# Regrouping the attention step so that ScalarE and VectorE take one head's tiles in runs of four

## The chip, the cores and the metric

The kernel runs on one core of a Trainium2 chip. The metric is the device time of one execution in microseconds; the time before is the median of three runs, 1446.75 us (1446.09 to 1447.6). Engines are named as in the profile: PE (TensorE), DVE (VectorE), ACT (ScalarE), POOL (GpSimd), SP (SyncE, which issues nearly all transfers).

## The reference, cut to what matters

One transformer layer over a batch of 2 sequences of 512 tokens, width 512, all in float32: attention with 32 heads of 128, then a gated feed-forward layer with low-rank additions.

```python
q, k, v = (x @ W + b for W, b in ((Wq, bq), (Wk, bk), (Wv, bv)))   # (2, 512, 4096)
q, k = rms_norm(q, gq), rms_norm(k, gk)                             # over all 4096
attn = softmax(q_h @ k_h.T / sqrt(128))                             # per batch and head, 512 x 512
x1 = layernorm(x + concat(attn @ v_h) @ Wo + bo)
out = layernorm(x1 + ffn(x1))
```

## The kernel before

The work goes in stages: the projections to q and k (to about 325 us), then for each batch `b` an attention loop over 32 heads followed by the product with Wo, then the feed-forward part. A float32 product is made of three matmuls on a high and a low part of each operand (`mm3`). Only the attention loops are changed. Each engine has a program of its own; inside an engine the order is the order of the source, between engines it is set by semaphores.

For a head `h` with tokens in four tiles `c` of 128 rows the chain of work is:

- SP loads k and q of the head (`load_k`, `load_q` in `next_qk`, buffers `e = h % 2`); ACT makes their high parts (L842, L845), POOL the low part of k (`k_low`, L672), DVE the low part of q (`q_low`, L1467).
- PE `scores(h, e, c)`: 3 matmuls for each c into one of four banks, shared by all heads.
- DVE `scale_scores` (L1503) copies a bank scaled into `slots` and takes the row maximum; POOL `neg_maxima` (L684) makes its negative; ACT `exps` (L975) takes the exponential in place with its row sum; DVE `invert_sums` (L1511, L1514) inverts two sums at a time.
- ACT `p_high` (L984) writes the high float16 part of the probabilities into `pieces[e]`, DVE `p_low` (L1520) the low part; SP `transpose_p` (L433) sends half of `pieces[e]` (two c) through a transposing transfer to `pT[e]`.
- PE `weighted(h, pair, e, j)`: 12 matmuls with v; ACT `store_o` (L996) takes the result out.

Values are made for a pair of heads: DVE `next_wv` casts the weights (L1188), POOL `wv_low` (L689) makes their low part, PE `values(half, c)` makes 12 matmuls of 256 columns (L1949, L1950, L1954), twice in each step, ACT `v_high` (L990) and DVE `v_low` (L1526) split the two banks.

A `head_step` of head h (two to a loop turn, even e = 0 and odd e = 1; a pair) works on three heads. On PE it is `scores(h + 2)`, `weighted(h)`, `values`. On DVE and ACT the tiles of head h + 1 and head h + 2 are interleaved: DVE goes scale(h+2,0), low(h+1,2), scale(h+2,1), low(h+1,3), scale(h+2,2), scale(h+2,3), q_low(h+3), invert(h+2,0), low(h+2,0), low(h+2,1), invert(h+2,1); ACT goes high(h+1,2), high(h+1,3), exp(h+2,0), exp(h+2,1), the high parts of k and q of head h+3, exp(h+2,2), high(h+2,0), exp(h+2,3), high(h+2,1), store(h). So p_high of a tile can come right after the inversion that needs the exponential just before it. SP issues one half of a transpose, the loads, then the other half. POOL does `wv_low` among the four `neg_maxima`, then `k_low(h+3)`. The last steps of a batch (`head_step(HEADS - 4 ...)` on) also split the first four heads for the product with Wo (`oT_high`, `oT_low`) and multiply them early (`first_heads`, `early_head`); then `merge_four(1)` starts.

## Time and profile before

| | us |
|---|---|
| median of 3 runs | 1446.75 |
| the profiled execution's own time | 1447.48 |
| its span, first to last instruction | 1445.6 |
| PE, DVE, ACT, POOL busy | 1273.5, 1023.6, 923.8, 323.1 |
| mean granted TensorE clock | 0.97 |

The 1.9 us between span and time lie outside the instructions. Busy time of PE counts overlapping, pipelined matmuls once; PEld is the weight load beside them. A row of the timeline gives start, duration, engine, line, operation, and in brackets the idle time before it with what ended it. On ACT and DVE one instruction's recorded duration overlaps the next one's start, so the price of an instruction in a row of such instructions is read from start to start.

### The profile page before, as it was taken

Reading aid. Unit: us, or ns where it says so; the run is one execution under the profiler, and the core shown is the slowest. Engines: PE = TensorE matmul, PEld = TensorE weight load, DVE = VectorE, ACT = ScalarE, POOL = GpSimd, SP = SyncE. Lnnn points to the kernel's source line nnn. Section 1 sums busy time; section 2 is a strip of 40 time slices with the busy share of each in tenths; the row PEclk is TensorE's granted clock in tenths of the full one; section 3 lists DMA queues with packets and bytes.
Section 4 is the critical chain, followed back from the end, with each engine's and each line's share of the span. In section 5 each row is a group of like instructions: output and inputs, shape, how many; then the busy total and the mean of one; then the engine's idle time right before and its main releaser. Section 6 shows DMA issues by size and latency. Waiting matters only on the chain.

```text
span 1445.6 us, 22291 instructions
## 1 busy us (share of the span) xinstructions
PE 1273.5 (88%) x6134; PEld 987.9 (68%) x6134; DVE 1023.6 (71%) x2305; ACT 923.8 (64%) x1717; POOL 323.1 (22%) x444
## 2 busy tenths in 40 slices
PE   9999999997787877877999777878787799999998
PEld 7888888885565655555787555655565578888886
DVE  7888888887777777778456877777777746555424
ACT  6877777767777777777345777777777634432322
POOL 0000000013333333333201333333333210022212
PEclk9999999999999999998999899999999899999999
DMA  5666755547677676766622786767767553412002
GB/s 197 213 199 207 231 186 195 202 163 178 147 169 165 154 170 147 176 159 132 197 88 88 159 200 146 177 154 160 164 146 174 124 161 129 156 38 64 12 0 88
DMA packets 371141, 217.21 MB, mean 150 GB/s; under 512 B 275264, under 2 KB 322064, under 8 KB 371104
## 3 DMA queue, kind: packets, MB, share of 16 engines
q1 hardware_dynamic: 370496, 215.19, 56.4%
q0 software_dynamic: 320, 1.05, 0.2%
q10 hardware_dynamic: 288, 0.52, 0.1%
q8 instruction: 18, 0.29, 0.1%
q14 instruction: 19, 0.16, 0.0%
HBM read 111.86 MB, written 37.75 MB: 103 GB/s over the span
## 4 chain that ended last, share of the span: by engine, by line
PE 46%; issue 33%; POOL 12%; DVE 5%; ACT 2%; POOLq 1%; DMA 1%; SPq 0%; ACTq 0%; DVEq 0%
PE bank L1777 8%; PE bank L1779 8%; PE bank L1778 8%; PE bank L1834 6%; PE bank L1835 6%; PE bank L1836 6%; POOL neg_max L684 6%; POOL w_lo L689 4%; POOL qk_lo L672 3%; DVE pieces L1520 1%; ACT slots L975 1%; DMA xraw<-xT 1%; POOLq L683 1%; DVE qk_lo L1467 0%; DVE xc_lo L1294 0%
## 5 line engine op out<-in xcount | busy, mean ns | idle before, releaser
L975 ACT ACTIVATE slots<-slots,neg_max,rq 128x512 f32<-128x512 f32 x256 | 206.5, 807 | 119.2 <-POOL neg_max L684 119.2
L1520 DVE SCALAR_TENSOR_TENSOR pieces<-slots,inv_sum,pieces 128x512 f16<-128x512 f32 x256 | 226.7, 887 | 77.9 <-ACT pieces L984 77.4
L984 ACT ACTIVATE pieces<-slots,inv_sum 128x512 f16<-128x512 f32 x256 | 176.7, 714 | 64.6 <-DVE inv_sum L1514 64.6
L1777 PE MATMUL bank<-qk_hi 128*128 128x512 f32 x256 | 117.4, 459 | 90.0 <-DVE qk_lo L1467 89.8
L672 POOL TENSOR_TENSOR qk_lo<-kbuf,qk_hi 128x512 fp32r<-128x512 f32 x64 | 84.1, 1314 | 390.0 <-ACT qk_hi L845 381.4
L1503 DVE CUSTOM_DVE_ANT_0 slots<-bank,rk_rows 128x512 f32<-128x512 f32 x256 | 171.1, 685 | 0.0
L684 POOL TENSOR_TENSOR neg_max<-row_max,neg_rq 128x1 f32<-128x1 f32 x256 | 91.2, 357 | 295.1 <-DVE row_max L1503 291.4
L1949 PE MATMUL bank<-w_hi,xT_hi 128*128 128x256 f32 x512 | 139.4, 305 | 0.0
L1777 PEld LDWEIGHTS bank<-qk_hi 128*128 128x128 f32 x256 | 54.0, 211 | 110.1 <-issue 99.8
L1950 PE MATMUL bank<-w_hi,xT_lo 128*128 128x256 f32 x512 | 127.8, 282 | 0.0
L689 POOL TENSOR_TENSOR w_lo<-w_stage,w_hi 128x512 fp32r<-128x512 f32 x64 | 85.4, 1336 | 181.7 <-DVE w_hi L1188 181.7
L1834 PE MATMUL bank<-xc_hi,ws_hi 128*128 128x512 f32 x310 | 121.8, 393 | 0.8 <-ACT c_out L817 0.8
L1835 PE MATMUL bank<-xc_lo,ws_hi 128*128 128x512 f32 x310 | 120.6, 389 | 0.0
L1836 PE MATMUL bank<-xc_hi,ws_lo 128*128 128x512 f32 x310 | 120.6, 389 | 0.0
L1467 DVE SCALAR_TENSOR_TENSOR qk_lo<-qbuf,gqk,qk_hi 128x512 fp32r<-128x512 f32 x64 | 74.0, 1157 | 59.3 <-ACT qk_hi L842 59.3
L1777 PE MATMUL bank<-pT_even,v_hi 128*128 128x512 f16 x128 | 51.5, 402 | 69.5 <-DVE v_lo L1526 58.9
L1779 PE MATMUL bank<-qk_hi,qk_lo 128*128 128x512 f32 x256 | 109.9, 429 | 0.0
L1778 PE MATMUL bank<-qk_lo,qk_hi 128*128 128x512 f32 x256 | 109.7, 429 | 0.0
L1357 DVE TENSOR_TENSOR acc<-acc,slots 128x512 f32<-128x512 f32 x124 | 85.3, 690 | 28.6 <-ACT slots L836 28.4
L1949 PEld LDWEIGHTS bank<-w_hi,xT_hi 128*128 128x128 f32 x512 | 97.7, 191 | 7.4 <-issue 0.3
L1950 PEld LDWEIGHTS bank<-w_hi,xT_lo 128*128 128x128 f32 x512 | 97.7, 191 | 1.7
L1777 PEld LDWEIGHTS bank<-pT_even,v_hi 128*128 128x128 f16 x128 | 12.7, 99 | 106.3 <-DVE v_lo L1526 73.5
(229 smaller groups left out, 3239.0 us busy)
## 6 DMA issues: line engine op xcount, KB each, us to landing
kq_scratch<-c_out SPq DMA_DIRECT2D x128, 256.0 KB, 2.6
w_stage<-wv SPq DMA_DIRECT2D x48, 512.0 KB, 4.6
kbuf<-kq_scratch SPq DMA_DIRECT2D x64, 256.0 KB, 3.8
qbuf<-kq_scratch SPq DMA_DIRECT2D x64, 256.0 KB, 3.4
w_stage<-wo SPq DMA_DIRECT2D x32, 512.0 KB, 3.4
ws_stage<-wq SPq DMA_DIRECT2D x16, 512.0 KB, 4.4
ws_stage<-wk SPq DMA_DIRECT2D x15, 512.0 KB, 3.9
gu_stage<-gate_w SPq DMA_DIRECT2D x5, 512.0 KB, 4.1
```

Source lines behind the costliest of these rows:

```text
L684: nc.gpsimd.tensor_tensor(neg_max[:, s:s + 1], row_max[:, s:s + 1], neg_rq[:, TC * of + c:TC * of + c + 1], ALU.mult).then_inc(max_ready, 1)
L975: nc.scalar.activation(slots[:, s, :], slots[:, s, :], ACT.Exp, bias=neg_max[:, s:s + 1], scale=rq[:, TC * of + c:TC * of + c + 1], accum_ ...
L984: nc.scalar.activation(pieces[e][:, c, 0:S], slots[:, s, :], ACT.Copy, scale=inv_sum[:, s:s + 1])\
L1520: nc.vector.scalar_tensor_tensor(pieces[e][:, c, S:2 * S], slots[:, s, :], inv_sum[:, s:s + 1], pieces[e][:, c, 0:S], ALU.mult, ALU.subtra ...
L1777: nc.tensor.matmul(dst, a[0], b_[0], start=first, stop=False)
L1778: nc.tensor.matmul(dst, a[0], b_[1], start=False, stop=False)
L1779: return nc.tensor.matmul(dst, a[1], b_[0], start=False, stop=last)
L1834: nc.tensor.matmul(dst, a[0], hi[:, k, :], start=first and k == 0, stop=False, skip_group_check=True)
L1835: nc.tensor.matmul(dst, a[0], lo[:, k, :], start=False, stop=False, skip_group_check=True)
L1836: last = nc.tensor.matmul(dst, a[1], hi[:, k, :], start=False, stop=k == 1, skip_group_check=True)
L1949: nc.tensor.matmul(dst, xT_hi[:, k, at:at + P], w_hi[0][:, k, :], start=k == 0, stop=False)
L1950: nc.tensor.matmul(dst, xT_lo[:, k, at:at + P], w_hi[0][:, k, :], start=False, stop=False)
```

## The change

DVE and ACT take the four tiles of one head in one run. In step h DVE does v_low (first half, even steps), the four `scale_scores` of h+2, v_low (second half), the four `p_low` of h+1, `q_low` of h+4, in odd steps `next_wv` for the next pair, then both `invert_sums` of h+2. ACT does `store_o` of h-1 first, v_high, the four `p_high` of h+1, the high parts of k and q of h+4, then the four `exps` of h+2, and in odd steps v_high for the next pair. POOL does `k_low(h+3)` ahead of the `neg_maxima`, with a new wait for the first scores of h+2, and `wv_low` at the end of odd steps. PE does `scores(h+2)`, `values`, `weighted(h)`. SP issues both halves of the transpose of h+1 after the loads. The first steps and the last ones of each batch are regrouped alike. No arithmetic is added or taken away.

```diff
--- before.py
+++ after.py
@@ -544,18 +544,17 @@
                     load_k(b, hh, e)
                     sp.wait_ge(q_ready, h0 + hh - 1)
                     load_q(b, hh, e)
-                transpose_p(h0, 0, 0)
+                for half in range(2):
+                    transpose_p(h0, 0, half)
                 next_qk(4, 0)
-                transpose_p(h0, 0, 1)
-                transpose_p(h0 + 1, 1, 0)
                 def step_loads(hh, e, p=None, more=True):
-                    transpose_p(h0 + hh + 1, 1 - e, 1)
                     if p is not None:
                         load_w(0, use0(b, "attend") + 2 + p, wv_v[:, :, bass.ds(p * W2 + 2 * W2, W2)])
                     if more:
                         next_qk(hh + 5, 1 - e)
-                    transpose_p(h0 + hh + 2, e, 0)
+                    for half in range(2):
+                        transpose_p(h0 + hh + 1, 1 - e, half)
                 def pair_loads(p):
                     step_loads(2 * p, 0, p)
...
@@ -702,21 +699,25 @@
                 for c in range(TC):
                     neg_maxima(h0 + 1, 1, c)
+                def wv_lows(use):
+                    for part in range(2):
+                        wv_low(use, part)
+
                 def step(hh, e, use=None, more=True):
+                    if more:
+                        pool.wait_ge(s_done, TC * (h0 + hh + 2) + 1)
+                        k_low(h0 + hh + 3, 1 - e)
                     for c in range(TC):
-                        if use is not None and c < 2:
-                            wv_low(use, c)
                         neg_maxima(h0 + hh + 2, e, c)
-                    if more:
-                        k_low(h0 + hh + 3, 1 - e)
+                    if use is not None:
+                        wv_lows(use)
+                wv_lows(use0(b, "attend") + 1)
                 with pool.Fori(0, PAIRS - 2) as p:
-                    step(2 * p, 0, use0(b, "attend") + p + 1)
-                    step(2 * p + 1, 1)
-                step(HEADS - 4, 0, use0(b, "attend") + PAIRS - 1)
-                step(HEADS - 3, 1, None, False)
-                for part in range(2):
-                    wv_low(use0(b, "merge"), part)
+                    step(2 * p, 0)
+                    step(2 * p + 1, 1, use0(b, "attend") + p + 2)
+                step(HEADS - 4, 0)
+                step(HEADS - 3, 1, use0(b, "merge"), False)
                 for e in range(2):
                     pool.wait_ge(pT_in[e], 32 * PAIRS * (b + 1))
                 if b == NB - 1:
@@ -1024,57 +1025,49 @@
                     act.wait_ge(s_done, TC * (h0 + hh - 1))
                     qk_high(hh, e, 0, pair)
                     qk_high(hh, e, 1, pair)
-                p_high(h0, 0, 0)
-                p_high(h0, 0, 1)
+                def p_highs(h, e):
+                    for c in range(TC):
+                        p_high(h, e, c)
                 next_qk(2, 0, PAIRS * b + 1)
-                exps(h0 + 1, 1, 0)
-                exps(h0 + 1, 1, 1)
-                p_high(h0, 0, 2)
-                p_high(h0, 0, 3)
-                exps(h0 + 1, 1, 2)
-                p_high(h0 + 1, 1, 0)
-                exps(h0 + 1, 1, 3)
-                p_high(h0 + 1, 1, 1)
+                p_highs(h0, 0)
+                for c in range(TC):
+                    exps(h0 + 1, 1, c)
+                next_qk(3, 1, PAIRS * b + 1)
                 v_high(PAIRS * b, 0)
                 def oT_high(hh, m, early=False):
                     nc.scalar.activation(oT_buffers(m, early)[0], os[:, hh, :], ACT.Copy).then_inc(oT_hi_ready, 1)
-                def head_step(hh, e, pair, more=True, next_heads=True, early=None):
+                def head_step(hh, e, pair, first=False, more=True, next_heads=True, early=None):
                     h = h0 + hh
+                    if not first:
+                        store_o(h - 1, 1 - e, hh - 1)
                     if e == 0:
                         v_high(pair, 1)
-                    p_high(h + 1, 1 - e, 2)
-                    p_high(h + 1, 1 - e, 3)
-                    if more:
-                        exps(h + 2, e, 0)
+                    p_highs(h + 1, 1 - e)
+                    if next_heads:
+                        next_qk(hh + 4, e, pair + 2)
                     if early is not None:
                         oT_high(early, early, True)
+                        oT_high(early + 1, early + 1, True)
                     if more:
-                        exps(h + 2, e, 1)
-                    if next_heads:
-                        next_qk(hh + 3, 1 - e, pair + 1 + e)
-                    if more:
-                        exps(h + 2, e, 2)
-                        p_high(h + 2, e, 0)
-                        exps(h + 2, e, 3)
-                    if early is not None:
-                        oT_high(early + 1, early + 1, True)
-                    if e and more:
-                        act.wait_ge(pT_used, TC * h + 4)
-                        v_high(pair + 1, 0)
-                    if more:
-                        p_high(h + 2, e, 1)
-                    store_o(h, e, hh)
-
...
@@ -1527,24 +1520,22 @@
                         v_lo[:, rows, :], bank[5 + half][:, :].rearrange("p (c n) -> p c n", c=2), v_scale[:, 0:1],
                         v_hi[:, rows, :], ALU.mult, ALU.subtract).then_inc(v_ready, 1)
+                def p_lows(h, e):
+                    for c in range(TC):
+                        p_low(h, e, c)
+
                 def first_pieces():
                     h1 = h0 + 1
-                    invert_sums(h0, 0, 0)
-                    invert_sums(h0, 0, 1)
-                    scale_scores(h1, 1, 0)
-                    p_low(h0, 0, 0)
-                    p_low(h0, 0, 1)
-                    scale_scores(h1, 1, 1)
+                    for half in range(2):
+                        invert_sums(h0, 0, half)
                     q_low(h0 + 2, 2, 0)
-                    scale_scores(h1, 1, 2)
-                    scale_scores(h1, 1, 3)
-                    p_low(h0, 0, 2)
-                    p_low(h0, 0, 3)
+                    for c in range(TC):
+                        scale_scores(h1, 1, c)
+                    p_lows(h0, 0)
+                    next_wv(use0(b, "attend") + 1, PAIRS * b)
                     invert_sums(h1, 1, 0)
-                    p_low(h1, 1, 0)
-                    p_low(h1, 1, 1)
-                    v_low(PAIRS * b, 0)
+                    q_low(h0 + 3, 3, 1)
                     invert_sums(h1, 1, 1)
                 def v_scales():
@@ -1597,39 +1588,29 @@
                 def head_step(hh, e, pair, use=None, more=True, next_q=True, between=()):
                     h = h0 + hh
-                    if use is not None:
-                        next_wv(use, pair)
+                    if e == 0:
+                        v_low(pair, 0)
                     if more:
-                        scale_scores(h + 2, e, 0)
+                        for c in range(TC):
+                            scale_scores(h + 2, e, c)
                     if e == 0:
                         v_low(pair, 1)
-                    p_low(h + 1, 1 - e, 2)
-                    if more:
-                        scale_scores(h + 2, e, 1)
-                    p_low(h + 1, 1 - e, 3)
+                    p_lows(h + 1, 1 - e)
                     for work in between[0:1]:
                         work()
-                    if more:
-                        scale_scores(h + 2, e, 2)
-                        scale_scores(h + 2, e, 3)
                     if next_q:
-                        q_low(h + 3, hh + 3, 1 - e)
-                    if more:
-                        invert_sums(h + 2, e, 0)
-                        p_low(h + 2, e, 0)
+                        q_low(h + 4, hh + 4, e)
+                    if use is not None:
+                        next_wv(use, pair + 1)
                     for work in between[1:2]:
                         work()
-                    if e and more:
-                        v_low(pair + 1, 0)
                     if more:
-                        p_low(h + 2, e, 1)
-                        invert_sums(h + 2, e, 1)
-                    for work in between[2:3]:
-                        work()
+                        for half in range(2):
+                            invert_sums(h + 2, e, half)
                 def pair_steps(p, odd=()):
-                    head_step(2 * p, 0, PAIRS * b + p, use0(b, "attend") + 1 + p)
-                    head_step(2 * p + 1, 1, PAIRS * b + p, between=odd)
+                    head_step(2 * p, 0, PAIRS * b + p)
+                    head_step(2 * p + 1, 1, PAIRS * b + p, use0(b, "attend") + 2 + p, between=odd)
...
@@ -2006,12 +1987,12 @@
                     if more:
                         for c in range(TC):
                             scores(h + 2, e, c)
+                    for work in fillers:
+                        work()
                     for j in range(TC):
                         if e == 0 and j % 2 == 0:
                             pe.wait_ge(v_ready, 2 * pair + j // 2 + 1)
                         weighted(h, pair, e, j)
-                    for work in fillers:
-                        work()
                 with pe.Fori(0, PAIRS - 1) as p:
                     for e in range(2):
@@ -2047,18 +2028,19 @@
                 def first_heads():
                     pe.wait_ge(w_ready[0], use0(b, "merge") + 1)
-                    pe.wait_ge(v_ready, 2 * PAIRS * (b + 1))
-                    for c in range(TC):
-                        if c == 2:
-                            pe.wait_ge(s_free, TC * HEADS * (b + 1) + 4)
+                    pe.wait_ge(s_free, TC * HEADS * (b + 1) + 4)
+                    for c in (2, 3, 0, 1):
+                        if c == 0:
+                            pe.wait_ge(v_ready, 2 * PAIRS * (b + 1))
                         first_two(c)
                 def early_head(m):
                     pe.wait_ge(w_ready[1], use1(b, "merge") + 1)
                     for c in range(TC):
                         merge_part(m, m, c, early=True)
-                head_step(h0 + HEADS - 2, 0, False, PAIRS * (b + 1) - 1, (first_heads, lambda: early_head(2)))
-                head_step(h0 + HEADS - 1, 1, False, PAIRS * (b + 1) - 1, (lambda: early_head(3),))
+                head_step(h0 + HEADS - 2, 0, False, PAIRS * (b + 1) - 1, (first_heads,))
+                head_step(h0 + HEADS - 1, 1, False, PAIRS * (b + 1) - 1, (lambda: early_head(2),))
+                early_head(3)
                 def merge_four(p, final=False):
                     for m in range(4):
```

## Rows read from the trace of the kernel before

**Rows 1.** The page: busy time of each engine over the span, and slices.

```profile
PE 1273.5 (88%) x6134; PEld 987.9 (68%) x6134; DVE 1023.6 (71%) x2305; ACT 923.8 (64%) x1717; POOL 323.1 (22%) x444
...
PE   9999999997787877877999777878787799999998
```

**Rows 2.** Busy time by stretches (named by the column line): projections, then two pairs.

```profile
core 0: us, PE busy (x) PEld busy (x) DVE busy (x) ACT busy (x) POOL busy (x), PEclk, DMA share, GB/s
150.00:200.00 50.00, 50.00 (x220) 41.08 (x219) 40.64 (x77) 39.41 (x74) 0.00 (x0) 1.00 0.65 216
...
501.30:524.10 22.80, 17.30 (x98) 12.47 (x96) 17.26 (x46) 16.82 (x33) 8.06 (x12) 1.00 0.71 161
524.10:546.90 22.80, 18.66 (x98) 13.53 (x96) 17.29 (x46) 16.80 (x33) 8.07 (x12) 0.93 0.71 161
```

**Rows 3.** Waits of the 13 pairs from 364.5 to 661: total us, times, longest.

```profile
ACT slots L975 <- POOL neg_max L684: 50.2, 52, 2.2
PE bank L1777 <- DVE qk_lo L1467: 38.1, 19, 2.3
DVE pieces L1520 <- ACT pieces L984: 30.1, 39, 0.9
ACT pieces L984 <- DVE inv_sum L1514: 27.6, 39, 0.9
DVE qk_lo L1467 <- ACT qk_hi L842: 26.8, 26, 1.0
PE bank L1777 <- DVE v_lo L1526: 22.9, 13, 1.8
```

**Rows 4.** Timeline of ACT: exponentials in a row, then other forms in a row.

```profile
325.49 0.80 ACT L975 ACTIVATE slots<-slots,neg_max,rq 128x512 f32<-128x512 f32 x1
326.28 0.80 ACT L975 ACTIVATE slots<-slots,neg_max,rq 128x512 f32<-128x512 f32 x1
...
362.38 0.71 ACT L984 ACTIVATE pieces<-slots,inv_sum 128x512 f16<-128x512 f32 x1
362.99 0.76 ACT L996 ACTIVATE os<-bank,bv_c,v_back 128x512 f32 x1
363.65 0.68 ACT L990 ACTIVATE v_hi<-bank,v_scale 128x512 f16<-128x512 f32 x1
364.23 1.33 ACT L984 ACTIVATE pieces<-slots,inv_sum 128x512 f16<-128x512 f32 x2
```

**Rows 5.** Timeline of DVE, with the POOL instruction beside one of them.

```profile
502.63 0.75 DVE L1526 SCALAR_TENSOR_TENSOR v_lo<-bank,v_scale,v_hi 128x512 f16<-128x512 f32 x1
...
503.29 1.84 DVE L1520 SCALAR_TENSOR_TENSOR pieces<-slots,inv_sum,pieces 128x512 f16<-128x512 f32 x1
503.32 1.27 POOL L689 TENSOR_TENSOR w_lo<-w_stage,w_hi 128x512 fp32r<-128x512 f32 x1
...
505.67 0.74 DVE L1520 SCALAR_TENSOR_TENSOR pieces<-slots,inv_sum,pieces 128x512 f16<-128x512 f32 x1
506.35 0.68 DVE L1503 CUSTOM_DVE_ANT_0 slots<-bank,rk_rows 128x512 f32<-128x512 f32 x1
506.96 0.68 DVE L1503 CUSTOM_DVE_ANT_0 slots<-bank,rk_rows 128x512 f32<-128x512 f32 x1
```

**Rows 6.** DMA in four stretches of 1 us: a transpose alone, then loads alone.

```profile
502.00:503.00 1.00, 0.00 (x0) 0.00 (x0) 1.00 (x5) 0.37 (x1) 1.00 (x1) 1.00 1.07 203
503.00:504.00 1.00, 0.57 (x3) 0.31 (x4) 1.00 (x2) 0.60 (x1) 1.00 (x3) 1.00 1.18 218
...
511.00:512.00 1.00, 1.00 (x7) 0.80 (x5) 0.72 (x1) 1.00 (x3) 0.00 (x0) 1.00 0.93 323
512.00:513.00 1.00, 1.00 (x6) 0.66 (x5) 0.62 (x1) 1.00 (x2) 0.00 (x0) 1.00 1.09 406
```

**Rows 7.** The transposing transfers: time on SP's queue (ns), and issue to landing (us).

```profile
L433 SPq DMA_TRANSPOSE pT_even<-pieces x64: 1317/1859/3032, 332.0 to 1139.8; - x64
...
DMA to landing us min/median/max: 4.2/4.3/5.1
```

**Rows 8.** Timeline of ACT: last exponentials of heads 2 and 31, batch 0, then batch 1.

```profile
351.24 0.80 ACT L975 ACTIVATE slots<-slots,neg_max,rq 128x512 f32<-128x512 f32 x1
...
679.26 0.80 ACT L975 ACTIVATE slots<-slots,neg_max,rq 128x512 f32<-128x512 f32 x1
...
812.80 0.80 ACT L975 ACTIVATE slots<-slots,neg_max,rq 128x512 f32<-128x512 f32 x1
...
1142.71 0.80 ACT L975 ACTIVATE slots<-slots,neg_max,rq 128x512 f32<-128x512 f32 x1
```

**Rows 9.** Timeline of PE: the first matmul of `merge_four(1)` in each batch.

```profile
703.82 0.50 PE L1777 MATMUL bank<-w_hi,pT_hi 128*128 128x512 f32 x1 [1.30 <-DVE w_lo L1193]
...
1170.13 0.50 PE L1777 MATMUL bank<-w_hi,pT_hi 128*128 128x512 f32 x1 [2.29 <-DVE w_lo L1193]
```

39 lines of the change are left out of this document (22 added, 17 removed).

## The prediction

> **What bounds the kernel now.** I read the page first [rows 1]. PE is busy 88% of the span, but its slices are not even: full in the projections and after them, and 7 or 8 tenths in two long stretches, the attention loops. So what this change can be worth lies there. The view of busy time by stretches shows the same in numbers [rows 2]: in the projections PE is busy 50.00 of 50.00 us; one pair of heads takes 22.80 us, in which PE is busy 17.30 us, DVE 17.26 and ACT 16.82. Pair after pair of that length follows; 15 of them in batch 0 fill 342 us, and two stand here. No engine is full, all three are three quarters full: the loop is bound by hand-overs, not by an engine. The view of waits of 13 such pairs names them [rows 3]: ACT's exponentials wait for the negated maxima (50.2 us, 3.9 us a pair), PE's scores for the low part of q (38.1, 2.9 a pair) and its weighted sums for the low part of v (22.9, 1.8 a pair), while DVE and ACT wait for each other in turn at the probabilities (30.1 and 27.6, each some 0.7 to 0.9 us a time) and DVE for q's high part (26.8, twice a pair 1.03). That is a ping-pong: ACT waits for DVE's inversion of the sum that ACT has just made, DVE waits for the high part that ACT makes next.
>
> **The change part by part.** Nothing is computed less, so all gain is idle time that goes. The loop is a pipeline over three heads, so I take the new order and ask what each engine's work for one pair costs back to back, then which wait still ends late.
>
> *PE.* 72 matmuls of 512 columns' worth a pair: 17.30 us at full clock [rows 2]. That row still has short gaps where a form changes (0.2 to 0.5 us), so I add 0.4 us: 17.7 us a pair, 8.85 a step.
>
> *ACT.* From start to start an exponential costs 0.80 us (326.28 - 325.49), a p_high 0.61, a store 0.66, a v_high 0.58 [rows 4]. The high parts of k and q together, by their busy time, 1.1 to 1.3. A pair: 8 x 0.80 + 8 x 0.61 + 2 x 0.66 + 2 x 0.58 + 2 x 1.15 = 16.1 us.
>
> *DVE.* A scale costs 0.61 (506.96 - 506.35) and a p_low 0.68 when undisturbed, but 1.84 beside a POOL instruction, where it ends 0.5 us after that one does [rows 5]; a v_low costs 0.66 there. A pair: 8 x 0.61 + 8 x 0.68 + 2 x 0.66 + 2 q_low at 0.7 to 1.1 + 0.7 for the casts + four inversions at 0.4 = 15.3 to 16.1. POOL's k_low now waits for the first scores of h+2 and so lies beside the scales, which read a bank and were not held up by POOL in the rows; its wv_low lies beside the inversions, v_low and scales of the next step. So most of the 1.1 us collisions go too.
>
> *The waits, followed through one step.* Call T the end of ACT's last exponential of head h+1. DVE inverts by T + 0.5. ACT meanwhile stores h-1 (0.66) and in even steps splits v twice (1.15), so the ping-pong wait is covered; the four p_high end at T + 4.3, k and q at T + 5.4, the four exponentials of h+2 at T + 8.7. DVE scales h+2 from T + 1.4 to T + 3.9, so all maxima are there a whole microsecond before the first exponential; p_low runs T + 4.5 to T + 7.2, q_low of h+4 to T + 7.9, a whole step ahead of its scores (before, it was the last thing ahead of them). So the 3.9, 2.9 and the 0.9 us waits have no place left. If the cover at the ping-pong failed it would cost 0.5 to 0.9 us a step.
>
> *What is late next: v.* In even steps v_low's first half now stands at the head of DVE's step, after a v_high that follows the last exponential, and PE's values wait for it: ready at T + 1.35, while PE, still in its scores, asks for it later than that. *POOL's new wait* holds neg_maxima(h+2) behind k_low (1.3 us); ACT wants the first one at T + 5.4, so it is covered. *The weights' low part*, 2.6 us of POOL at the end of the odd step, is due at values + 1 us: about 2 us of slack.
>
> *The transposes.* They are two a head, 1.9 us each on SP's queue and 4.3 us to landing [rows 7]. Before, the two halves were half a step apart; now they are issued back to back, so I put the second's landing at 5.6 us after the last p_low (0.5 us left of the first issue, 1.9 of its own, 2.6 of moving, and 0.6 of start and end). The loop that this closes is p_low(h+1), transposes, weighted(h+1) 2.6, scores(h+4) 2.8, scale 0.7, v_low 0.7, four p_low 2.7: 15.1 us in a time of 17.7. It holds, with 2.6 us to spare. The loads of k, q and v's weights keep their place ahead of the transposes.
>
> The sum for the loops: from the end of head 2's last exponential to head 31's there are 29 steps in each batch; now 679.26 - 351.24 = 328.0 us and 1142.71 - 812.80 = 329.9 us [rows 8], together 657.9, 11.34 a step. At 8.85 they take 513.3: 144.6 us less.
>
> *The ends.* At the start, the run of four exponentials of head 1 and of head 2 ends sooner: by the same prices head 2's last comes about 5 us earlier (346.8 for 352.0). At the end, from head 31's last exponential to `merge_four(1)` it is now 23.8 and 26.6 us [rows 8, 9], of which PE's own work of 72 matmuls (17.30 / 72 = 0.24 each at most) is some 17; with the early heads placed in the wait for the last transposes I get about 20. So 4 to 6 us a batch. Together about 18 us for both batches, bounds 0 and 26.
>
> The rest (projections, product with Wo, feed-forward) is not touched: PE-bound there or not, it shifts as a whole. Sum against the profiled execution: 1447.5 - 144.6 - 18 = 1284.9, and as this execution lies within 1 us of the median, 1285.
>
> The Trainium skill bears on one row. While a transpose alone moves, the 16 DMA engines are full (share 1.07 and 1.18) at 203 to 218 GB/s; loads reach 323 to 406 at the same share [rows 6]. So a transpose here takes about 2.6 us of all engines, four of them 10.4 us a pair. The Trainium skill (Advanced Engine Details and Errata, X-Bar Transpose (TRN2)) says that transposing transfers are as fast as ordinary ones, 350 to 400 GB/s expected. By that an estimate would be 2.6 x 211 / 375 = 1.5 us each and 6 a pair, and the queue below would be no danger; the trace has the slower figure, and I go by it.
>
> **The rivals.**
>
> *The forecast: PE becomes the bound.* 8.5 to 9.2 us a step, ends 10 to 26: 1447.5 - 657.9 + 58 x 8.5 - 26 = 1257 at one end (all POOL collisions and every PE gap gone), 1313 at the other.
>
> *A hand-over survives.* DMA is the candidate: its share is 0.71 of 22.8 = 16.2 us a pair [rows 2], 92% of 17.7. Queueing that puts the second landing at 9 to 10 us instead of 5.6 makes the loop above 18.5 to 19.5 and more; likewise p_low meeting POOL (8 x 1.1 at worst, some 20 us of DVE a pair), the ping-pong at 0.9 a step, or the clock: half of the pairs now have 0.93 and PE busy 18.66 [rows 2]. Each gives 9.3 to 10.3 us a step: 1447.5 - 657.9 + 58 x 9.8 - 18 = 1340, from 1311 to 1370. For it: four resources near 90%. Against: the slacks above; and the clock stays 1.00 where PE has no gaps in the projections [rows 2].
>
> *The regrouping does half of what it says.* If ACT and DVE fall into lockstep, each waiting for the other's whole run, a step is the four scales, four exponentials, inversion, first p_high and four p_low in a row: 2.5 + 0.4 + 3.2 + 0.5 + 0.7 + 2.7 = 10.0, plus q, stores and v where uncovered (1 to 1.3): 11.0 to 11.3, that is 1410 to 1427, and up to 1445 if the ends give nothing. Against: each run has another head's run to cover it.
>
> *Slower.* Both halves of a transpose wait now for the fourth p_low, and PE, in order, stands at weighted(h) with the next scores behind it. If the queue of transfers gets so full that the second landing comes over 13.3 us after the last p_low, the loop exceeds 22.8 us; at 16 it is 25.5 a pair, 1447.5 + 58 x 1.4 - 18 = 1511. It takes three times today's 4.3; no transfer in the rows has over 5.1.
>
> **How the numbers follow.** Chances: PE-bound 0.63, a hand-over survives 0.27, lockstep 0.06, slower 0.04. The predicted time is the first's, 1285. The range takes the first whole, and of the second all up to 9.8 us a step: 1257 to 1340. About 0.2% (3 us) is what a measurement of this kernel can tell from no change: faster 0.94, same 0.02, slower 0.04.
>
> **What would show it.** Right: a pair takes 17.3 to 18.4 us; PE is busy over 93% in the loop and its clock 1.00; the wait of L975 for neg_max and of PE for qk_lo all but vanish; p_low shows no 1.84. Wrong: PE's first matmul of weighted(h) ended by the transposes (queue), L1520's mean still near 890 ns (POOL), a wait of p_high for inv_sum each step (hand-over), or PE busy with a clock of 0.93. A pair above 20 us would refute the forecast.

## The result

The changed kernel takes 1292.26 us (median of 4 runs, 1289.13 to 1293.49) against 1447.17 us for the kernel before in the same comparison (4 runs, 1446.09 to 1449.47): a ratio of 0.892, with an interval of 0.890 to 0.895. The forecast was 1285, with 1257 to 1340 around it.

The page of the kernel after, lines as in [rows 1], with the shares of the chain of waits by engine as the last one:

```profile
PE 1238.4 (96%) x6134; PEld 980.6 (76%) x6134; DVE 1018.1 (79%) x2305; ACT 909.7 (70%) x1717; POOL 298.6 (23%) x444
...
PE   9999999999799999998999699999998899999998
...
PE 52%; DVE 29%; issue 11%; ACT 6%; DVEq 1%; DMA 1%; ACTq 0%; SPq 0%
```

The same line of the chain for the kernel before:

```profile
PE 46%; issue 33%; POOL 12%; DVE 5%; ACT 2%; POOLq 1%; DMA 1%; SPq 0%; ACTq 0%; DVEq 0%
```

The two long stretches of sevens and eights on PE have become nines. Busy time is about the same on DVE and ACT (1018.1 for 1023.6, 909.7 for 923.8), so on these two engines the 154 us of span that went are idle time. But the chain already says something that the forecast did not: what took the place of "issue" and POOL is DVE (5 to 29%) far more than PE (46 to 52%).

Busy time by stretches of the kernel after, a long one, then the pairs from one first matmul of the values to the next (columns as in [rows 2]):

```profile
400.00:550.00 150.00, 147.04 (x835) 109.88 (x833) 146.58 (x399) 141.81 (x280) 61.81 (x103) 1.00 0.96 212
500.05:517.28 17.23, 16.86 (x96) 12.64 (x97) 16.82 (x47) 16.20 (x33) 7.14 (x12) 1.00 0.95 215
517.28:534.52 17.24, 16.87 (x97) 12.65 (x97) 16.83 (x47) 16.40 (x33) 7.13 (x12) 1.00 0.94 204
```

A pair takes 17.23 us for 22.80 before. PE is busy 98%, DVE 98% and ACT 94 to 95%, the clock is at its full 2.4 GHz level (1.00) and the DMA engines' share is 0.96. Four resources are close to full at once, so this view alone cannot say which one sets the pace.

The waits of 360 to 600 us, where [rows 3] had six of 23 to 50 us:

```profile
POOL qk_lo L669 <- PE bank L1760: 52.0, 13, 4.0
POOL neg_max L681 <- DVE row_max L1496: 48.6, 99, 5.5
POOL w_lo L686 <- DVE w_hi L1181: 39.2, 13, 3.0
ACT os L997 <- PE bank L1760: 12.4, 27, 0.8
...
PE bank L1930 <- DVE v_lo L1519: 4.8, 14, 0.4
...
PE bank L1758 <- DMA pT_odd<-pieces: 0.8, 1, 0.8
ACT pieces L985 <- DVE inv_sum L1507: 0.6, 1, 0.6
```

All of [rows 3] is gone from PE, DVE and ACT but for single waits of 0.8 and 0.6 us, and nearly all the waiting is POOL's (it has the time: 23% busy). But one short wait recurs 14 times, once a pair: PE's values for v's low part, 4.8 us in all, 0.4 at most. It is the only wait of PE that comes again in each pair, and DVE is its releaser.

What DVE does just ahead of that, in the timeline of the kernel after (DVE and POOL, and PE's first matmul of the values last; an inversion of the even step stands first, for comparison):

```profile
506.27 0.16 DVE L1504 TENSOR_SCALAR inv_sum<-row_sum 128x2 f32<-128x2 f32 x1
...
512.79 0.76 DVE L1181 CAST w_hi<-w_stage 128x512 fp32r<-128x512 f32 x2
513.29 2.65 POOL L686 TENSOR_TENSOR w_lo<-w_stage,w_hi 128x512 fp32r<-128x512 f32 x2 [3.02 <-DVE w_hi L1181]
513.46 1.26 DVE L1504 TENSOR_SCALAR inv_sum<-row_sum 128x2 f32<-128x2 f32 x1
514.75 0.17 DVE L1507 RECIPROCAL inv_sum<-inv_sum 128x2 f32<-128x2 f32 x1
514.83 1.14 DVE L1504 TENSOR_SCALAR inv_sum<-row_sum 128x2 f32<-128x2 f32 x1
...
515.90 1.29 POOL L669 TENSOR_TENSOR qk_lo<-kbuf,qk_hi 128x512 fp32r<-128x512 f32 x1
...
516.39 0.75 DVE L1519 SCALAR_TENSOR_TENSOR v_lo<-bank,v_scale,v_hi 128x512 f16<-128x512 f32 x1 [0.22 <-issue]
517.28 0.38 PE L1930 MATMUL bank<-w_hi,xT_hi 128*128 128x256 f32 x1 [0.28 <-DVE v_lo L1519]
```

An instruction on two elements a partition takes 1.26 and 1.14 us beside POOL's low part of the weights, 0.16 us otherwise: it ends when the POOL instruction ends. `next_wv` starts POOL's `wv_low`, and the odd step's two inversions come right behind it on DVE. So 2.1 us of DVE's "busy" 16.8 are standing still, v_low is late by as much, and PE waits for v_low. The Trainium skill (SBUF — State Buffer, Who interferes with whom) has this rule: a vector instruction in a two-port mode, which `tensor_scalar` can enter, and GpSimd lock each other out for a whole instruction, while one with at most one SBUF input outside those modes does not contend. The trace agrees on both sides: the `tensor_scalar` is held, while the reciprocal (0.17, beside the second w_lo) and v_low, with one of its two tiles in a bank (0.75, beside POOL's k_low of 515.90), keep their length beside POOL. That DVE's `tensor_scalar` really ran in such a mode no row shows; what the rows show is that it is held.

Where the time went, from the same marks as [rows 8, 9]. ACT's last exponentials of heads 2 and 31 in each batch, then the first matmul of `merge_four(1)`:

```profile
347.68 0.80 ACT L976 ACTIVATE slots<-slots,neg_max,rq 128x512 f32<-128x512 f32 x1
...
599.09 0.80 ACT L976 ACTIVATE slots<-slots,neg_max,rq 128x512 f32<-128x512 f32 x1
...
728.63 0.80 ACT L976 ACTIVATE slots<-slots,neg_max,rq 128x512 f32<-128x512 f32 x1
...
986.40 0.80 ACT L976 ACTIVATE slots<-slots,neg_max,rq 128x512 f32<-128x512 f32 x1
```

```profile
622.96 0.50 PE L1758 MATMUL bank<-w_hi,pT_hi 128*128 128x512 f32 x1 [1.30 <-DVE w_lo L1186]
...
1015.13 0.79 PE L1758 MATMUL bank<-w_hi,pT_hi 128*128 128x512 f32 x1 [5.09 <-DVE w_lo L1186]
```

| us | before | after | difference |
|---|---|---|---|
| start to head 2's last exponential | 351.2 | 347.7 | -3.6 |
| 29 steps of batch 0 | 328.0 | 251.4 | -76.6 |
| tail of batch 0 to `merge_four(1)` | 24.6 | 23.9 | -0.7 |
| to head 2's last exponential of batch 1 | 109.0 | 105.7 | -3.3 |
| 29 steps of batch 1 | 329.9 | 257.8 | -72.1 |
| tail of batch 1 to `merge_four(1)` | 27.4 | 28.7 | +1.3 |
| to the end of the span | 275.5 | 276.5 | +1.0 |
| sum | 1445.6 | 1291.6 | -154.0 |

The loops gave 148.7 us (forecast 144.6), the ends 6.3 (forecast 18), and the part behind them lost 1.0. Batch 1 gave less because its pairs take 17.4 us, and three near its start take longer, 19.8, 20.2 and 18.6 from first values to first values (723.95 to 782.55). In the first two DVE also does pieces of the norm (busy 18.8 and 18.9 us for 16.8 to 17.0). But all three run at a mean granted clock of 0.91 to 0.92, with PE busy 18.0 to 18.2 us for 16.86 at 1.00, and in the third, without any norm, PE is the full one. The first whole pair of batch 0 (343 to 362 us, clock 0.87, PE busy 18.94 of 19.00) is like it. Ahead of both stretches PE had been much idle (busy 12.23 of 20.00 us and 11.92 of 21.05). So DVE sets the pace of the steady pairs only.

### The profile page after: what moved, and what is told of

It is laid out like the page before. It is cut to its first block, busy times and chain, and to the rows that moved or that the text cites. A ratio compares the mean times of both kernels' runs of the same rounds, so it can differ in the third digit from the quotient of the medians.

```text
span 1291.6 us, 22443 instructions
## 1 busy us (share of the span) xinstructions
PE 1238.4 (96%) x6134; PEld 980.6 (76%) x6134; DVE 1018.1 (79%) x2305; ACT 909.7 (70%) x1717; POOL 298.6 (23%) x444
## 3 DMA queue, kind: packets, MB, share of 16 engines
q0 software_dynamic: 320, 1.05, 0.2%
## 4 chain that ended last, share of the span: by engine, by line
PE 52%; DVE 29%; issue 11%; ACT 6%; DVEq 1%; DMA 1%; ACTq 0%; SPq 0%
DVE pieces L1513 12%; PE bank L1758 10%; PE bank L1760 9%; PE bank L1759 9%; PE bank L1815 7%; PE bank L1816 7%; PE bank L1817 7%; DVE inv_sum L1504 4%; ACT pieces L985 3%; DVE qk_lo L1460 3%; DVE w_hi L1181 2%; DVE v_lo L1519 2%; ACT qk_hi L843 1%; DVE row_max L1496 1%; DVE inv_sum L1507 1%
## 5 line engine op out<-in xcount | busy, mean ns | idle before, releaser
L1513 DVE SCALAR_TENSOR_TENSOR pieces<-slots,inv_sum,pieces 128x512 f16<-128x512 f32 x256 | 174.9, 745 | 0.0
L985 ACT ACTIVATE pieces<-slots,inv_sum 128x512 f16<-128x512 f32 x256 | 163.9, 713 | 8.6 <-DVE inv_sum L1507 8.6
L1496 DVE CUSTOM_DVE_ANT_0 slots<-bank,rk_rows 128x512 f32<-128x512 f32 x256 | 163.8, 686 | 5.0 <-issue 5.0
L1760 PE MATMUL bank<-qk_hi,qk_lo 128*128 128x512 f32 x256 | 100.5, 392 | 0.0
L1759 PE MATMUL bank<-qk_lo,qk_hi 128*128 128x512 f32 x256 | 99.8, 390 | 0.0
L681 POOL TENSOR_TENSOR neg_max<-row_max,neg_rq 128x1 f32<-128x1 f32 x256 | 63.5, 249 | 129.5 <-DVE row_max L1496 125.8
L997 ACT ACTIVATE os<-bank,bv_c,v_back 128x512 f32 (+1 forms) x64 | 49.9, 780 | 61.6 <-PE bank L1760 61.3
L1504 DVE TENSOR_SCALAR inv_sum<-row_sum 128x2 f32<-128x2 f32 x128 | 86.5, 676 | 1.8 <-ACT slots L976 1.8
L1935 PE MATMUL bank<-w_lo,xT_hi 128*128 128x256 f32 x512 | 84.0, 287 | 0.0
L837 ACT ACTIVATE slots<-c_out 128x512 f32<-128x512 f32 x124 | 77.3, 624 | 3.3 <-DVE c_out L1328 1.8
```

The lines of the kernel that those rows point to most:

```text
L985: nc.scalar.activation(pieces[e][:, c, 0:S], slots[:, s, :], ACT.Copy, scale=inv_sum[:, s:s + 1])\
L1496: nc.vector.tensor_tensor_reduce(out=slots[:, s, :], in0=bank[s_banks[c]][:, :], in1=rk_rows[of][:, :], scale=1.0, scalar=FLOAT_MIN, op0=A ...
L1513: nc.vector.scalar_tensor_tensor(pieces[e][:, c, S:2 * S], slots[:, s, :], inv_sum[:, s:s + 1], pieces[e][:, c, 0:S], ALU.mult, ALU.subtra ...
L1759: nc.tensor.matmul(dst, a[0], b_[1], start=False, stop=False)
L1760: return nc.tensor.matmul(dst, a[1], b_[0], start=False, stop=last)
```

## The experiments

The theory after the result: PE's own work sets the pair, and the parts of the change each take away one wait. The rivals: DVE sets it, through its two stalled inversions; the transfers set it, at 0.96 of full; or one part (PE's order, or the earlier q) did all of it and the regrouping nothing. The first four runs take the parts one by one, the next four load and unload each of the three resources, the last four settle what was open. Ratios are to the kernel before, run beside them.

### PE's order alone

The kernel before, but in the loop PE makes `values` ahead of `weighted(h)`, as the change does.

```diff
                     if more:
                         for c in range(TC):
                             scores(h + 2, e, c)
+                    for work in () if not more else fillers:
+                        work()
                     for j in range(TC):
...
                         weighted(h, pair, e, j)
-                    for work in fillers:
+                    for work in fillers if not more else ():
                         work()
```

> The kernel before with one part of the change alone: in the loop TensorE does the values ahead of the weighted sums. Theory (DVE and ACT wait for each other tile by tile, PE only follows): a pair stays at 22.3 to 23.3 us, the time at 1435 to 1460 us. Rival (the order on PE is what frees the loop): 18 to 20.5 us a pair, 1330 to 1380 us.

1479.85 us, ratio 1.023 (1.020 to 1.026): slower by 34 us. A pair takes 23.5 to 24.1 us, longer than the 22.3 to 23.3 expected. Timeline of PE in this kernel:

```profile
461.28 0.38 PE L1949 MATMUL bank<-w_hi,xT_hi 128*128 128x256 f32 x1 [2.00 <-DVE w_hi L1188]
...
464.34 1.01 PE L1954 MATMUL bank<-w_lo,xT_hi 128*128 128x256 f32 x3 [1.85 <-POOL w_lo L689]
```

DVE's cast stands at the head of an even step, and PE now asks for it and for its low part 2.6 us of `weighted` sooner: 3.9 us of new waits a pair, partly absorbed elsewhere. (The clock adds a little: PE's granted clock is 0.93 in 400 to 550 us here and 0.95 in the kernel before.) The order of one engine is no gain by itself; it asks for weights cast a step earlier, which the change does on DVE (`next_wv` at the end of the odd step); that cast was not tried with the tiles interleaved.

### k and q a step earlier, tiles still interleaved

```diff
                     if next_heads:
-                        next_qk(hh + 3, 1 - e, pair + 1 + e)
+                        next_qk(hh + 4, e, pair + 2)
...
                     if next_q:
-                        q_low(h + 3, hh + 3, 1 - e)
+                        q_low(h + 4, hh + 4, e)
```

> The kernel before with one part alone: k and q of a head are split one step earlier (head h+4 in step h), tiles still interleaved. Theory (the ping-pong at the probabilities bounds the loop): PE's wait for qk_lo, 2.9 us a pair, goes, but nothing follows from it: 22.3 to 23 us a pair, 1430 to 1450 us. Rival (the late q bounds the loop): 19 to 20.5 us a pair, 1345 to 1390 us.

1436.78 us, ratio 0.994 (0.991 to 0.996): 9 us faster, 22.5 us a pair. Waits of 360 to 600 us in this kernel:

```profile
ACT slots L975 <- POOL neg_max L684: 41.8, 42, 2.2
PE bank L1779 <- POOL qk_lo L672: 30.1, 22, 1.5
PE bank L1779 <- DVE v_lo L1527: 27.5, 22, 1.8
DVE pieces L1521 <- ACT pieces L984: 24.9, 32, 0.9
```

PE's wait for q's low part (38.1 us in the 13 pairs of [rows 3], 2.9 a pair) is gone, and in its place stands one of 30.1 in some 10.7 pairs, 2.8 a pair, for k's, which comes at the end of POOL's step as before. The ping-pong of ACT and DVE is untouched (DVE's wait is 2.3 us a pair, as before). Part of the 9 us may be the clock, which is 1.00 in 400 to 550 us here and 0.95 in the kernel before; that was not told apart.

### The change without PE's new order

```diff
                             scores(h + 2, e, c)
-                    for work in fillers:
+                    for work in () if more else fillers:
                         work()
...
                         weighted(h, pair, e, j)
+                    for work in fillers if more else ():
+                        work()
```

> The changed kernel with the weighted sums ahead of the values again, in the loop. Theory A (DVE is full and sets the pace, PE has 0.6 us a pair to spare and its order is free): 17.2 to 17.6 us a pair, 1290 to 1303 us. Theory B (the transposes now land so late that PE needs the values as cover): PE waits for pT at the weighted sums, 18.3 to 20 us a pair, 1322 to 1375 us. I hold B for the likelier.

1409.8 us, ratio 0.975 (0.972 to 0.978): 118 us of the 155 are gone, and a pair takes 21.5 us. What ends late is none of what I had written down, and not the transposes. The waits of 400 to 560 us:

```profile
PE bank L1758 <- DVE v_lo L1519: 25.4, 15, 1.8
DVE w_hi L1181 <- PE bank L1935: 22.6, 8, 2.8
ACT pieces L985 <- DVE inv_sum L1507: 20.7, 15, 1.6
```

It is a ring through v. With `values` last in PE's step, the cast at the end of the odd step waits for PE to leave the weights' buffer (2.8 us); the inversions queued behind the cast wait with it and then meet POOL; v_low waits behind them; and PE's `weighted(h)` waits for v_low. `values` ahead of `weighted(h)` frees the buffer 2.6 us sooner. So PE's order is no fine tuning: DVE's runs of four need it.

### The change with k and q as near as before

k and q of head h+3 are split in step h, POOL's k_low comes after the maxima without its wait, and SP sends the transposes ahead of the loads.

```diff
                 def step_loads(hh, e, p=None, more=True):
+                    for half in range(2):
+                        transpose_p(h0 + hh + 1, 1 - e, half)
...
-                    if more:
-                        pool.wait_ge(s_done, TC * (h0 + hh + 2) + 1)
-                        k_low(h0 + hh + 3, 1 - e)
                     for c in range(TC):
                         neg_maxima(h0 + hh + 2, e, c)
+                    if more:
+                        k_low(h0 + hh + 3, 1 - e)
...
-                        next_qk(hh + 4, e, pair + 2)
+                        next_qk(hh + 3, 1 - e, pair + 1 + e)
...
-                        q_low(h + 4, hh + 4, e)
+                        q_low(h + 3, hh + 3, 1 - e)
```

> The changed kernel with k and q of head h+3 split in step h as before (k_low after the maxima, transposes issued ahead of the loads), tiles still in runs of four. Theory (the runs of four are the gain, the lead of q a small part): 17.3 to 18.6 us a pair, 1293 to 1335 us. Rival (the lead of q is needed for the runs of four to overlap): over 20 us a pair, over 1375 us.

1357.69 us, ratio 0.939 (0.935 to 0.943), 19.8 us a pair: between the two expectations. At least two of the moved things cost. Timeline of this kernel:

```profile
483.40 1.28 POOL L669 TENSOR_TENSOR qk_lo<-kbuf,qk_hi 128x512 fp32r<-128x512 f32 x1
...
483.76 3.45 DVE L1511 SCALAR_TENSOR_TENSOR pieces<-slots,inv_sum,pieces 128x512 f16<-128x512 f32 x4
...
488.11 0.49 PE L1755 MATMUL bank<-qk_hi 128*128 128x512 f32 x1 [1.53 <-DVE qk_lo L1458]
...
489.12 0.69 DVE L1494 CUSTOM_DVE_ANT_0 slots<-bank,rk_rows 128x512 f32<-128x512 f32 x1 [0.70 <-issue]
```

q_low is again the last thing ahead of its scores (1.53 us of PE), and DVE then waits for the scores. And k_low, after the maxima, falls on p_low, whose run of four takes 3.45 us instead of the 2.73 in the changed kernel. The trace parts the 2.6 us that a pair is longer: two p_lows a pair are held (the mean of all is 959 ns in 400 to 550 us, for 745 in the change), 1.7 us a pair, and DVE's wait for the scores is 0.7 a pair. So of the 65 us that this gives back k_low's place is the larger part and the late q the smaller; what SP's order does among them was not tried alone.

### POOL's w_lo held back until the inversions are done

The changed kernel with a wait on POOL ahead of `wv_low`.

```diff
                     if use is not None:
+                        pool.wait_ge(inv_ready, 4 * (h0 + hh + 2) + 4)
                         wv_lows(use)
+                pool.wait_ge(inv_ready, 4 * (h0 + 1) + 4)
                 wv_lows(use0(b, "attend") + 1)
```

> The changed kernel with one wait added: POOL begins the low part of v's weights only when the two inversions of the step are done, so that they no longer stand behind it (1.26 and 1.14 us for 0.16 each). Theory A (DVE is the bound of the loop, by this collision): DVE gets 2.2 us a pair back, PE becomes the bound at 16.7 to 17.0 us a pair, 0.25 to 0.5 less than 17.24: 1277 to 1286 us. Rival (PE already is the bound, DVE only follows): 17.2 to 17.3 us a pair, 1289 to 1294 us.

1269.22 us, ratio 0.878 (0.876 to 0.879): 23 us faster than the change, from POOL's added wait alone. A pair takes 16.48 us. Timeline and busy time of this kernel:

```profile
488.64 0.16 DVE L1506 TENSOR_SCALAR inv_sum<-row_sum 128x2 f32<-128x2 f32 x1
...
489.53 2.54 POOL L686 TENSOR_TENSOR w_lo<-w_stage,w_hi 128x512 fp32r<-128x512 f32 x2 [4.08 <-DVE inv_sum L1509]
```

```profile
400.00:550.00 150.00, 149.87 (x871) 115.49 (x870) 139.04 (x420) 147.57 (x291) 65.42 (x111) 1.00 1.01 222
```

The inversions are back at 0.16 us, and now PE is full, 149.87 of 150, with DVE at 93%. ACT is close behind at 147.57, but PE waits for nobody in this stretch, while ACT does three times for PE (0.8 us). The gain is more than either expectation had: a pair is shorter by 0.75 us where 0.25 to 0.5 was expected, since PE's work had been put at 16.7 to 17.0. So in the changed kernel the stalled inversions set the pace (rival: DVE), and 16.5 us is PE's real work for a pair.

### A third less of PE's work on the values

The changed kernel without the third product of the values (high part of x by low part of the weights): 16 of the 48 matmuls of the values in a pair are left out.

```diff
                         nc.tensor.matmul(dst, xT_hi[:, k, at:at + P], w_hi[0][:, k, :], start=k == 0, stop=False)
-                        nc.tensor.matmul(dst, xT_lo[:, k, at:at + P], w_hi[0][:, k, :], start=False, stop=False)
-                    if use is not None:
-                        pe.wait_ge(w_ready[0], use + 1)
-                    for k in range(KC):
-                        last = nc.tensor.matmul(dst, xT_hi[:, k, at:at + P], w_lo[0][:, k, :], start=False,
+                        if k == KC - 1 and use is not None:
+                            pe.wait_ge(w_ready[0], use + 1)
+                        last = nc.tensor.matmul(dst, xT_lo[:, k, at:at + P], w_hi[0][:, k, :], start=False,
                                                 stop=k == KC - 1)
```

> The changed kernel without the third product of the values (high x times low weights), 16 of 48 matmuls of 256 columns a pair: 1.9 us less PE work a pair. Theory A (DVE bounds the loop): 17.1 to 17.25 us a pair, the time falls by 0 to 4 us: 1287 to 1293. Rival (PE bounds it): 1.5 to 1.9 us a pair less, 1235 to 1248 us.

1308.06 us, ratio 0.904 (0.902 to 0.906): 16 us *slower* than the change, 18.34 us a pair; neither expectation had that. Were PE the bound, this would have been faster. Busy time and timeline of this kernel:

```profile
400.00:550.00 150.00, 125.87 (x657) 89.03 (x656) 146.71 (x374) 133.35 (x265) 62.22 (x97) 0.98 0.89 198
```

```profile
457.47 1.82 POOL L669 TENSOR_TENSOR qk_lo<-kbuf,qk_hi 128x512 fp32r<-128x512 f32 x1 [3.04 <-PE bank L1760]
...
458.05 1.26 DVE L1504 TENSOR_SCALAR inv_sum<-row_sum 128x2 f32<-128x2 f32 x1
```

PE has 24 us idle out of 150, DVE is as full as before (146.7). A quicker PE finishes the scores sooner, so POOL's k_low starts sooner and now lies on the even step's inversion too, 1.26 for 0.16 us: of the `tensor_scalar`s of 400 to 550 us 25 of 33 are held, for 18 of 36 in the change, so three a pair for two. That is 1.1 us a pair, and 17.24 + 1.1 = 18.34.

### Both together

> Both: the third product of the values left out, and POOL's wait for the inversions. Theory A: with the collision gone DVE has 15.0 us of work a pair and PE 14.7, so the next bound shows, ACT with 16.1 or the transposes with the loads (a DMA share of 0.95 of 17.24 is 16.4): 16.0 to 16.5 us a pair, 1255 to 1270 us. Rival (DMA is already full at 17.24): no faster than 17.0 us a pair, 1283 us or more.

1277.53 us, ratio 0.883 (0.881 to 0.885). The pairs are uneven, 15.3 to 18.9 us from the third of batch 0 on, 16.8 in the mean: between the two expectations. Less work on PE is again no gain, but 8 us worse than `pool_late` alone. PE is busy 134.3 of 150 here; it waits 30 times for a transpose, 52 us over the run, at a DMA share of 1.00. So with DVE's stalls and a part of PE's work gone it is mostly the transfers that hold PE. Why it is worse and not only equal I can name in part: k_low again meets an inversion in most pairs (1.12 us in the trace).

### One more transfer a step

The changed kernel with one transfer of 256 KB more in each step, from DRAM to DRAM, ahead of the loads.

```diff
                 def step_loads(hh, e, p=None, more=True):
+                    sp.wait_ge(spare_in, 16 * ((HEADS - 4) * b + hh) + 16)
+                    sp.dma_start(spare[:, :], kq_dram[0, 0, 0:1, :, :].rearrange("a p n -> p (a n)"))\
+                        .then_inc(spare_in, 16)
```

> The changed kernel with one more transfer of 256 KB in each step, from device memory to device memory, issued ahead of the loads; nothing computes on it. At the 323 to 406 GB/s of loads it takes at least 0.65 us of all engines, 1.3 us or more a pair. Theory (the DMA engines have under 1 us a pair to spare, a share of 0.95): the transposes land later and a pair takes 18 to 19.5 us, 1312 to 1355 us. Rival (the share of 0.95 is no real load, there is slack): under 17.5 us a pair, 1292 to 1300 us.

1290.4 us, ratio 0.892 (0.890 to 0.895): no cost, though the share rises from 0.96 to 1.05:

```profile
400.00:550.00 150.00, 143.71 (x836) 110.12 (x835) 146.56 (x402) 142.62 (x281) 59.83 (x104) 1.00 1.05 243
```

The transposes do land later, as the waits of 360 to 600 us in this kernel show:

```profile
PE bank L1767 <- DMA pT_odd<-pieces: 10.0, 13, 1.7
```

That is 0.8 us a pair, and the 0.4 us for v_low are gone from the same list: PE waits at another place for the same end, since DVE sets it. In the changed kernel the transfers have slack, at least the 0.65 us a step that the transfer was estimated at, and a share near 1 was no proof that they bind.

### The same transfer beside POOL's late w_lo

> POOL's wait for the inversions, and one more transfer of 256 KB a step. Theory (at 16.5 us a pair the transfers have no slack left, PE already waited for transposes at times): 16.9 to 18 us a pair, 1280 to 1312 us. Rival (slack as at 17.24 us, where the same transfer cost nothing): 16.4 to 16.7 us a pair, 1267 to 1275 us.

1298.45 us, ratio 0.897 (0.896 to 0.899): here the same transfer costs 29 us. Most pairs take 16.7 to 18.2 us, in the median 17.3 in batch 0 and 17.5 in batch 1. Waits over the whole run:

```profile
PE bank L1769 <- DMA pT_odd<-pieces: 28.9, 24, 4.6
```

So with `pool_late` PE and the transfers are both near their limit, and in the steady pairs of the change itself only DVE is. The median pairs of `more_dma` are as long, 17.2 and 17.5 us: with the extra transfer both kernels may run at the transfers' own pace, only just above that of the change.

### Early q and PE's order, tiles still interleaved

Both edits of the first two experiments in the kernel before.

> The kernel before with the lead of q and the new order on TensorE together, tiles still interleaved on DVE and ACT. Theory (without the runs of four neither helps, since next_wv stands at the head of the even step and the values right behind it): 22.3 to 23.8 us a pair, 1432 to 1480 us. Rival (the two free the loop together, the runs of four add little): under 20.5 us a pair, under 1380 us.

1481.82 us, ratio 1.024 (1.022 to 1.026), 23.8 us a pair. The early q's 9 us are gone beside PE's order. What pays is therefore in the rest of the change. Which part of the rest is not told apart: PE still waits 2.7 us a pair for the cast of the weights (18.7 us in 7 waits, 400 to 560 us), which the change makes at the end of the odd step, and its granted clock is 0.86 here. A kernel with the two edits and the early cast, but with tiles interleaved, was not run, so the runs of four are not shown to be needed by themselves.

### k_low without its wait

```diff
                     if more:
-                        pool.wait_ge(s_done, TC * (h0 + hh + 2) + 1)
                         k_low(h0 + hh + 3, 1 - e)
```

> The changed kernel without POOL's new wait for the first scores ahead of k_low. Theory (the wait's worth is to hold k_low off DVE's p_low, which needs the port that POOL holds): in the odd step k_low begins right behind the maxima, a p_low stands behind it for 0.7 to 1.1 us, DVE is the bound, so 17.9 to 18.4 us a pair, 1310 to 1328 us. Rival (the wait is idle): 17.2 to 17.4 us a pair, 1289 to 1297 us.

1307.9 us, ratio 0.904 (0.902 to 0.906), 17.95 us a pair: 16 us slower without the wait. Timeline of this kernel:

```profile
454.78 1.28 POOL L669 TENSOR_TENSOR qk_lo<-kbuf,qk_hi 128x512 fp32r<-128x512 f32 x1
...
455.14 3.45 DVE L1512 SCALAR_TENSOR_TENSOR pieces<-slots,inv_sum,pieces 128x512 f16<-128x512 f32 x4
```

k_low runs as soon as its input is there, that is on p_low: 3.45 - 2.73 = 0.72 us, seen here once a pair, and 17.95 - 17.24 = 0.71. The wait holds k_low until DVE has turned to the scales, which read a bank. It costs nothing and is worth 16 us. In `after_q_near`, where k_low stands right behind the maxima in both steps, two p_lows a pair are held and not one.

### The change with two gates more

`pool_late` had a price in the tails: PE waited 4.15 us there in each batch for the last low part of the weights. So the wait is left out at the last weights, and POOL's additions of the bias, which in the change ran beside DVE's low parts of the heads' results (L1646) and of Wo (L1186), now wait for these.

```diff
                     if use is not None:
+                        if more:
+                            pool.wait_ge(inv_ready, 4 * (h0 + hh + 2) + 4)
                         wv_lows(use)
+                pool.wait_ge(inv_ready, 4 * (h0 + 1) + 4)
                 wv_lows(use0(b, "attend") + 1)
...
+                pool.wait_ge(w_ready[1], use1(b, "merge") + 2)
                 pool.wait_ge(res_in, 32 * (b + 1))
```

> The changed kernel with POOL's wait for the inversions in the loop only, not at the last weights of a batch, and with POOL's additions of the bias held until the first four heads behind the early ones are split. Theory: the loop of pool_late (16.5 us a pair), and 1 to 2 us less at each end of a batch, where PE waited 4.15 and 4.14 us for w_lo and 3.35 for DVE: 1263 to 1268 us. Rival (the ends are hidden elsewhere): 1268 to 1271 us.

1258.99 us (5 runs, 1257.54 to 1260.66), ratio 0.870 (0.869 to 0.871): 33 us (2.6%) below the change, and 10 below `pool_late`, also 4 below the lower end of what was expected. A pair takes 16.48 us. The tail of batch 1 in the change, first, and in this kernel:

```profile
1008.21 6.32 POOL L734 TENSOR_TENSOR slots<-slots,bo_rows 128x512 f32<-128x512 f32 x4 [5.50 <-DMA bo_rows<-bo]
1008.78 2.95 DVE L1646 TENSOR_TENSOR pT_lo<-os,pT_hi 128x512 fp32r<-128x512 f32 x2 [12.58 <-ACT pT_hi L1039]
...
1011.65 3.42 DVE L1186 TENSOR_TENSOR w_lo<-w_stage,w_hi 128x512 fp32r<-128x512 f32 x2
```

```profile
981.62 0.50 PE L1762 MATMUL bank<-w_hi,pT_hi 128*128 128x512 f32 x1 [1.30 <-DVE w_lo L1190]
```

In this kernel each of the two pairs of low parts takes 1.29 us for 2.95 and 3.42, and PE's wait ahead of `merge_four(1)` is 1.30 us for 5.09. No instruction of work is added or left out; three waits on POOL put its work where DVE is not held by it.

## Why the prediction was right, and where it was not

The time came within 0.6% of the forecast, and its case, a loop of 8.5 to 9.2 us a step, is what ran (8.78). That the hand-overs would go and bring the gain was right. But the engine named as the next bound was not the one that sets the steady pairs, and the number owes something to luck: PE's pair was put 1.2 us too long, DVE's lacked 2.1 us of standing still, and the loops gave 4 us too much where the ends gave 12 too little.

- **What bounds the kernel before** held. The waits named from [rows 3] are those that went, and none of the parts tried with the tiles interleaved brought more than 9 us.
- **PE's 17.7 us a pair** was mis-sized: 16.5 to 16.6. PE's busy time in [rows 2], 17.30 us, must hold pauses in its feed, for full back to back, in `pool_late`, the same work is 16.48; and I added 0.4 us to it for more.
- **"So most of the 1.1 us collisions go too"** is the step that failed. The prediction had `wv_low` beside "the inversions, v_low and scales" and took that to be harmless, since [rows 5] showed only a p_low held. The first instruction of an inversion, the `tensor_scalar`, is held too: 1.26 and 1.14 us for 0.16. The trace of before had no inversion beside a POOL instruction (mean 159 ns in 400 to 550 us), so it was a meeting that no row had priced. Its bound from above, one `wv_low` each, 2 x 1.1 us, was to be had from [rows 5], and would have given 15.3 to 16.1 + 2.2 = 17.5 to 18.3 for DVE: the true bound. Measured, DVE is 17.24, of which about 15.1 is its own work with 0.2 of loop turn, and 2.1 the standing. So DVE, not PE, is the bound of the changed loop's steady pairs; that PE is 98% busy beside it hid this, and `less_pe` and `pool_late` showed it.
- **p_low** held: mean 745 ns in the loop, none of 1.84, and q_low 745 ns for 1147 before. **POOL's new wait** was costed at nothing, as covered. It is covered, but what it is worth was missed: it keeps k_low off p_low, 16 us.
- **v is late next** held in place, and not in price: "PE asks for it later than that" was 0.3 to 0.4 us a pair off, since v_low came behind the stalled inversions (T + 3.7 by the rows around 513.46 and 516.39, where I had T + 1.35). That this term hangs on PE's order, and that undoing it costs 118 us, stood nowhere in the prediction.
- **The transposes** held. For the odd head whose p_low end at 505.7 the second transpose was issued at 506.69 and landed 4.6 to 4.7 us later, 5.7 us after p_low's end where 5.6 was forecast. PE asked for it at 511.51, so the room at that place was 0.1 to 0.2 us only. A delay there costs nothing yet (`more_dma`), but 29 us where a pair takes 16.5 us; the forecast had put the slack of this loop at 2.6 us.
- **The ping-pong and the lockstep**: one wait of p_high for an inversion, 0.6 us, in 240 us. The clock was 1.00 in the steady pairs as said, but 0.87 and 0.91 to 0.92 in four near the heads of the loops, where PE was busy 18.0 to 18.9 us: the sign "PE busy with a clock of 0.93" came true there, at some 8 us in all over both batches, the pieces of the norm among them. In the kernel before, the prediction counted half of the pairs at 0.93; of nine in a row from 387 us it is six.
- **The ends** were mis-sized: 6.3 us for 18, below the range's 10 that went with the forecast, though within the bounds of 0 to 26. At the start I took the runs to stand back to back, but ACT waited for the inversions of head 1, which met POOL (1.22 us for 0.16 at 340.68):

```profile
342.14 1.33 ACT L985 ACTIVATE pieces<-slots,inv_sum 128x512 f16<-128x512 f32 x2 [1.55 <-DVE inv_sum L1507]
```

  In the tails I took PE to run through, and it waits for low parts that come late where POOL and DVE meet: the one above in `merge_four(1)`, 5.09 us, and this one, behind two w_lo of POOL that take 3.28 us for 2.65:

```profile
603.56 0.50 PE L1758 MATMUL bank<-w_hi,early_hi 128*128 128x512 f32 x1 [2.57 <-POOL w_lo L686]
```

- **Which sign would have refuted it.** Of the signs named, the waits, the 1.84 and PE's 93% came out right. The pair did not quite: 17.23 us lies just under the "17.3 to 18.4", which followed from PE's work. And none could have told PE's bound from DVE's, for "PE is busy over 93%" is true of both. A sign that could is a wait that comes again on the engine named as the bound: the one left on PE, of 0.3 to 0.4 us for v_low, once a pair.
- **The rivals.** PE as the bound is refuted for the change and true of `pool_late`. A hand-over that survives, with "p_low meeting POOL" as one of its forms, was the nearest to the truth in its cause, at 17.24 instead of 18.6 to 20.6 us a pair. (Its "8 x 1.1 at worst" would make DVE's pair 24 to 25 us and not "some 20"; nothing else was worked out from that.) Slower was far: in the change no transpose landed over 6.3 us after its issue.

## What to carry to other kernels

When two engines pass tiles back and forth, give each a run of another unit's tiles; but move with it whatever the new order makes late (here the values and their weights), since the parts tried with interleaved tiles and the late cast were worth -9, +34 and +35 us, and the whole -155. Then look in the trace for tiny vector instructions that last as long as a POOL instruction beside them, and gate the POOL instruction by a semaphore to a place where the vector engine reads a bank. When several engines are over 95% busy, take work from one and add work to another before saying which is the bound.

## What the runs showed of the hardware that I had not expected

- A `tensor_scalar` on 128x2 elements waits out a whole POOL instruction of 1.3 us (1.26 and 1.14 for 0.16 us); a `reciprocal` of the same size does not (0.17).
- Taking a ninth of PE's work (16 short matmuls of a pair) made the kernel 16 us slower, by shifting when POOL starts.
- A share of the DMA engines of 1.05 in the profile went with no loss at 17.2 us a pair; the same transfer cost 29 us with POOL's wait, at share 1.06. The share alone does not tell the two apart.
